# Head projections and head attention of three layers put into one phase of the kernel

**Trace summary.** The page is one execution under the profiler, slowest core; times in us unless marked ns, Lnnn a source line. Parts: engine busy times, 40 slices in busy tenths (PEclk is TensorE's granted clock), DMA queues, the critical chain, the costliest instruction groups (busy, mean ns, idle before and its releaser), DMA issues. The chain is left out here.

```text
span 2943.7 us, 39760 instructions
## 1 busy us (share of the span) xinstructions
PE 2242.6 (76%) x13814; PEld 1660.3 (56%) x13818; DVE 1797.3 (61%) x3630; ACT 1200.4 (41%) x1701; POOL 824.2 (28%) x691
## 2 busy tenths in 40 slices
PE   6499638985699638989899985799752946809992
PEld 5233328984333327878787864333242945709992
DVE  4389347875589366757575772577352755725663
ACT  2177515642177514444444432366532522304440
POOL 3100243334100213434343432000035245141114
PEclk7599769997699768999999997699876977959996
DMA  4433017733422003222222224322004521124313
GB/s 145 157 95 95 19 58 238 225 122 117 157 70 66 5 15 113 82 86 87 81 87 81 87 96 165 85 58 65 7 6 146 183 57 43 44 90 161 116 51 95
DMA packets 163098, 276.30 MB, mean 94 GB/s; under 512 B 19360, under 2 KB 99641, under 8 KB 162848
## 3 DMA queue, kind: packets, MB, share of 16 engines
q1 hardware_dynamic: 152624, 250.81, 27.0%
q0 software_dynamic: 7680, 18.52, 2.2%
q10 hardware_dynamic: 2640, 4.92, 0.7%
HBM read 206.99 MB, written 67.90 MB: 93 GB/s over the span
## 5 line engine op out<-in xcount | busy, mean ns | idle before, releaser
L830 ACT ACTIVATE att_probs<-att_ST 128x1024 f32<-128x1024 f32 x384 | 378.4, 1023 | 316.9 <-PE att_ST L720 198.9
L76 POOL TENSOR_TENSOR experts_W_low<-experts_raw,experts_W_high 128x768 fp32r<-128x768 f32 x136 | 251.0, 1847 | 437.4 <-ACT experts_W_high L2072 437.4
L813 DVE TENSOR_REDUCE att_M<-att_SA 128x1 f32<-128x512 f32 x512 | 316.5, 682 | 90.8 <-PE att_SA L705 88.7
L705 PE MATMUL att_SA<-att_Ks,att_Qs 48*128 48x512 f32 x768 | 307.3, 549 | 81.0 <-DMA att_Qs<-qparts 35.7
L76 DVE TENSOR_TENSOR experts_hid_low<-experts_full,experts_hid_high 128x512 fp32r<-128x512 f32 x136 | 244.8, 1800 | 105.6 <-ACT experts_hid_high L2077 105.6
L705 PEld LDWEIGHTS att_SA<-att_Ks,att_Qs 48*128 48x128 f32 x768 | 128.1, 205 | 260.6 <-DVE att_M L813 122.1
L76 POOL TENSOR_TENSOR matrices_W_low<-matrices_raw,matrices_W_high 128x2048 fp32r<-128x2048 f32 x29 | 133.8, 4614 | 365.6 <-ACT matrices_W_high L1730 365.6
L81 PE MATMUL experts_Y<-matrices_W_high,experts_hT_high 128*128 128x256 f32 x768 | 226.4, 295 | 1.8 <-DVE experts_hT_low L76 1.8
L83 PE MATMUL experts_Y<-matrices_W_high,experts_hT_low 128*128 128x256 f32 x768 | 214.4, 279 | 0.0
L82 PE MATMUL experts_Y<-matrices_W_low,experts_hT_high 128*128 128x256 f32 x768 | 214.3, 279 | 0.0
L757 PE MATMUL att_O<-att_probs,att_Vg 128*32 128x512 f32 x1536 | 212.0, 625 | 1.6 <-ACT att_probs L830 1.6
(11 more groups left out here) (375 smaller groups left out, 6022.5 us busy)
## 6 DMA issues: line engine op xcount, KB each, us to landing
experts_raw<-in_w_gated SPq DMA_DIRECT2D x136, 384.0 KB
matrices_raw<-in_L_ffn_w SPq DMA_DIRECT2D x32, 1024.0 KB, 6.5
att_Qs<-qparts SPq DMA_DIRECT2D x96, 192.0 KB, 3.7
matrices_raw<-in_L_ffn_W SPq DMA_DIRECT2D x16, 1024.0 KB, 7.0
att_Ks<-kparts SPq DMA_DIRECT2D x72, 200.0 KB
kparts<-proj_parts_high SPq DMA_DIRECT2D x24, 512.0 KB
qparts<-proj_parts_high SPq DMA_DIRECT2D x24, 512.0 KB
matrices_raw<-in_L_ffn_c_fc SPq DMA_DIRECT2D x8, 1024.0 KB, 6.6
```

The costliest lines, as they stand in the source:

```text
L76: return vector.tensor_tensor(pair.low, full, pair.high.bitcast(F32), ALU.subtract)
L705: nc.tensor.matmul(SA[:, slot, :], Qs[rows, g, j2, qt * P:(qt + 1) * P], Ks[rows, g, j2, :], start=True, stop=True).then_inc(sa_ready, 1)
L813: ins = nc.vector.tensor_reduce(M[:, G % 2, c:c + 1], SA[:, at % RING, :], AX.X, ALU.max)
L830: nc.scalar.activation(probs[:, kt % 2, j2], ST[:, j2], ACT.Exp).then_inc(exp_done, 1)
```

**Timings so far.**

| what | before |
|---|---|
| median of 3 runs | 2941.19 us (2936.08 to 2944.37) |
| profiled execution, its own time / its span | 2945.53 us / 2943.7 us |
| PE, DVE, ACT, POOL busy, share of the span | 76%, 61%, 41%, 28% |
| mean granted PE clock | 0.859 of full |
| maxima of layers 0 and 1 on DVE (L813) | 512, 682 ns each, 316.5 us in all |
| exponentials on ACT (L830) | 384, 1023 ns each |
| DMA over the whole span | 276.30 MB, mean 94 GB/s |

**Computes.**

```python
def heads(x, ctx, Wq, bq, Wk, bk, Wv, bv, Wo, bo, rope=False, mask=None):
    split = lambda a: a.reshape(4, 512, 16, 16).transpose(0, 2, 1, 3)
    q, k, v = split(x @ Wq.T + bq), split(ctx @ Wk.T + bk), split(ctx @ Wv.T + bv)
    if rope:                       # layer 1
        q, k = apply_rope(q, cos, sin), apply_rope(k, cos, sin)
    scores = einsum('bhqd,bhkd->bhqk', q, k) / sqrt(16)
    if mask is not None:           # layer 2
        scores = where(mask == 0, -1e9, scores)
    out = einsum('bhqk,bhkd->bhqd', softmax(scores), v)
    return out.transpose(0, 2, 1, 3).reshape(4, 512, 256) @ Wo.T + bo

x = x + heads0(layernorm(x), ctx); x = x + moe0(layernorm(x))
x = x + heads1(layernorm(x), ctx); x = x + moe1(layernorm(x))
x = x + heads2(layernorm(x), ctx); x = x + moe2(layernorm(x))
x = x + attention3(layernorm(x), ctx); x = x + moe3(layernorm(x))
```

**Change tried.** The projection phase is gone as a phase. Its work is cut into 24 items, six for a batch (keys for two halves of the heads, queries for two, values for two pairs of tiles). The attention phase begins with the 12 items of the first two batches; the other 12 follow one by one behind every third of the first 36 maximum scores. The scores' PSUM banks take the projections, and the exponentials' buffer is the ring of four slots from which the parts are stored, so no exponential starts before all parts are stored. Each part is stored once (two stores of 256 KB for an item), and the loads read it twice: four DMAs for a stack where there were two. The rows of ones that setup stored in DRAM are now set in the key stacks by POOL. In layers 0 and 2 the bias is added by ACT and not by DVE. The mask's phase comes ahead of the projections. A ring of three buffers of masked scores becomes one of two.

```diff
-        ones = ph.sb("ones", [P, S])
-        ones_set, ones_stored = ph.sem("ones_set"), ph.sem("ones_stored")
...
-                sp.wait_ge(ones_set, 1)
-                sp.dma_start(k.kparts[:, SR:SR + MR, :].rearrange("h r (c t) -> h (r c) t", t=S), ones[:]).then_inc(ones_stored, 16)
...
-def heads_project_phase(nc, k, w, layer, rope):
...
+        self.spread_all = ph.sb("spread", [P, NG, P])
+        self.spread, self.spread_src = self.spread_all[0:3 * H], io["c_spread"]
...
+def heads_attend_phase(nc, k, w, o, layer, rope, masked):
...
+        ITEMS = 6
+        FIRST = 2 * ITEMS
+        EVERY = LEAD // (B * ITEMS - FIRST)
+        SLOTS = 4
+        QK = ("k", "q")
+        scale = {"k": 1.0, "q": 1.0 if rope else DH ** -0.5}
+        bias, tabs = w.bias, w.tabs
+        full = o.raw[:].rearrange("p (i g) d -> p i (g d)", i=2)
+        other = ph.sb("other", [P, 2, S]) if rope else None
+        q_bias = ph.sb("q_bias", [P, KD])
...
+        parts = Pair(*(probs[:, i].rearrange("p a b s -> p (a b) s").bitcast(F32R) for i in range(2)))
...
-        masked_scores = ph.sb("masked_scores", [P, RING, S]) if masked else None
+        masked_scores = o.spread_all[:].rearrange("p g q -> p (g q)").bitcast(BF16).rearrange("p (i s) -> p i s", i=2)
...
-        LOADS = 16 * RT
+        LOADS = 16 * 2 * RT
...
+        def item(p):
+            b, i = divmod(p, ITEMS)
+            if i < 4:
+                return QK[i // 2], i % 2, b, 4 * b + i
+            return "v", i - 4, b, 2 * b + i - 4
+        def item_behind(n):
+            q, after = divmod(n, EVERY)
+            return FIRST + q if after == EVERY - 1 and FIRST + q < B * ITEMS else None
+        def load_stack(eng, stack, source, order, sem, b, g):
             for r in range(RT):
                 heads = slice(g * GH + r * J2, g * GH + (r + 1) * J2)
-                eng.dma_start(Qs[r * RP:r * RP + SR, g].bitcast(F32),
-                              k.qparts[heads, :, b * S:(b + 1) * S].rearrange("h r t -> r h t")).then_inc(q_loaded[g], 16)
-
-        def load_keys(eng, b, g):
-            for r in range(RT):
-                heads = slice(g * GH + r * J2, g * GH + (r + 1) * J2)
-                eng.dma_start(Ks[r * RP:r * RP + SR + MR, g].bitcast(F32),
-                              k.kparts[heads, :, b * S:(b + 1) * S].rearrange("h r t -> r h t")).then_inc(k_loaded[g], 16)
+                for row, part, n in order:
+                    eng.dma_start(stack[r * RP + row * DH:r * RP + (row + n) * DH, g].bitcast(F32),
+                                  source[heads, part * DH:(part + n) * DH, b * S:(b + 1) * S].rearrange("h r t -> r h t")
+                                  ).then_inc(sem[g], 16)
+        def load_stacks(eng, b, g):
+            for i in range(2):
+                eng.wait_ge(stored[i], 16 * 2 * (b + 1))
+            load_stack(eng, Ks, k.kparts, ((0, 0, 2), (2, 0, 1)), k_loaded, b, g)
+            for i in range(2, 4):
+                eng.wait_ge(stored[i], 16 * 2 * (b + 1))
+            load_stack(eng, Qs, k.qparts, ((0, 0, 1), (1, 0, 2)), q_loaded, b, g)
...
+                def store(s):
+                    b, i = divmod(s, SLOTS)
+                    dst = (k.kparts, k.qparts)[i // 2]
+                    heads, tokens = slice(i % 2 * 8, (i % 2 + 1) * 8), slice(b * S, (b + 1) * S)
+                    sp.wait_ge(high_ready, s + 1)
+                    sp.dma_start(dst[heads, 0:DH, tokens], parts.high[:, s % SLOTS].bitcast(F32)).then_inc(stored[s % SLOTS], 16)
+                    sp.wait_ge(low_ready, s + 1)
+                    sp.dma_start(dst[heads, DH:2 * DH, tokens], parts.low[:, s % SLOTS].bitcast(F32)).then_inc(stored[s % SLOTS], 16)
+                for s in range(SLOTS):
+                    store(s)
+                sp.wait_ge(ones_set, 1)
                 for g in range(NG):
-                    load_queries(sp, 0, g)
+                    load_stacks(sp, 0, g)
+                    store(SLOTS + 2 * g)
+                    store(SLOTS + 2 * g + 1)
                 place_maxima(0)
-                for full, src in o.loads:
-                    sp.dma_start(full[:], src).then_inc(out_needs, 16)
+                for s in range(3 * SLOTS, 4 * SLOTS):
+                    store(s)
+                for needed, src in o.loads:
+                    sp.dma_start(needed[:], src).then_inc(out_needs, 16)
...
+                    if G + 2 == NGB:
+                        sp.dma_start(o.spread, o.spread_src).then_inc(out_needs, 16)
                     if b + 1 < B:
                         sp.wait_ge(st_ready, J2 * TPB * (G + 1))
-                        load_queries(sp, b + 1, g)
-                        load_keys(sp, b + 1, g)
+                        load_stacks(sp, b + 1, g)
...
+                BANKS = 2 if rope else 4
+                def taken(p):
+                    what, m, b, i = item(p)
+                    if what == "v":
+                        pe.wait_ge(v_taken, i + 1)
+                    else:
+                        pe.wait_ge(qk_taken, i + 1)
+                def last_items(p):
+                    for i in range(p - BANKS, p):
+                        taken(i)
+                def project(p):
+                    what, m, b, i = item(p)
+                    if p >= BANKS:
+                        taken(p - BANKS)
+                    room = ST[:, p % 2] if rope else ST[:, p % 4 // 2, p % 2:p % 2 + 1]
+                    if what == "v":
+                        for half in range(2):
+                            tok = b * S + (2 * m + half) * P
+                            for kd in range(KD):
+                                mm = product(nc, room[:, 0, half * D:(half + 1) * D], k.ctxT[:, kd, tok:tok + P],
+                                             w.W["Wv"][:, kd, :], kd == 0, kd == KD - 1)
+                        mm.then_inc(v_ready, 1)
+                        return
+                    src = k.xnT if what == "q" else k.ctxT
+                    for way, name in enumerate(("W" + what, "W" + what + "_turn")[:2 if rope else 1]):
+                        for kd in range(KD):
+                            mm = product(nc, room[:, way, :], w.W[name][:, kd, m * P:(m + 1) * P],
+                                         src[:, kd, b * S:(b + 1) * S], kd == 0, kd == KD - 1)
+                    mm.then_inc(qk_ready, 1)
...
+                for p in range(FIRST):
+                    project(p)
                 for n in range(LEAD):
                     maxima_scores(n)
+                    if item_behind(n):
+                        project(item_behind(n))
+                last_items(B * ITEMS)
...
+                        if at >= 2:
+                            dve.wait_ge(sa_free, at - 1)
+                        ins = nc.vector.tensor_tensor_reduce(masked_scores[:, at % 2, :], SA[:, at % RING, :],
...
+                def turn_pairs(p):
+                    what, m, b, s = item(p)
+                    if what == "v":
+                        return
+                    if s >= 2:
+                        dve.wait_ge(low_ready, s - 1)
+                    f, o = full[:, s % 2, :], other[:, s % 2, :]
+                    dve.wait_ge(qk_ready, s + 1)
+                    nc.vector.scalar_tensor_tensor(out=f, in0=ST[:, p % 2, 0, :], scalar=bias["b" + what][:, m:m + 1],
+                                                   in1=tabs["cos" + what][:], op0=ALU.add, op1=ALU.mult).then_inc(turn_ready, 1)
+                    nc.vector.scalar_tensor_tensor(out=o, in0=ST[:, p % 2, 1, :], scalar=bias["b" + what + "_turn"][:, m:m + 1],
+                                                   in1=tabs["sin" + what][:], op0=ALU.add, op1=ALU.mult).then_inc(qk_taken, 1)
+                    dve.wait_ge(turn_ready, s + 1)
+                    dve.wait_ge(qk_taken, s + 1)
+                    nc.vector.tensor_tensor(f, f, o, ALU.add).then_inc(full_ready, 1)
...
+                    if rope and n < LEAD and item_behind(n):
+                        turn_pairs(item_behind(n))
...
+                def take(p):
+                    what, m, b, i = item(p)
+                    bank = ST[:, p % 2, 0] if rope else ST[:, p % 4 // 2, p % 2]
+                    if what == "v":
+                        act.wait_ge(v_ready, i + 1)
+                        t = b * TPB + 2 * m
+                        nc.scalar.copy(k.V[:, t:t + 2, :], bank).then_inc(v_taken, 1)
+                        return
+                    if not rope:
+                        if i >= 2:
+                            act.wait_ge(low_ready, i - 1)
+                        act.wait_ge(qk_ready, i + 1)
+                        nc.scalar.activation(full[:, i % 2, :], bank, ACT.Identity, scale=scale[what],
+                                             bias=q_bias[:, m:m + 1] if what == "q" else bias["bk"][:, m:m + 1]
+                                             ).then_inc(qk_taken, 1)
+                        act.wait_ge(qk_taken, i + 1)
+                    else:
```

(123 more changed lines are left out.)

**Outcome.** The edit saved 3.0% of the run time.

| | before | after |
|---|---|---|
| median | 2940.07 us (2936.08 to 2944.37, 4 runs) | 2851.69 us (2845.41 to 2856.05, 4 runs) |
| ratio to before | 1 | 0.9698, 95% interval 0.967 to 0.9725 |
| profiled execution, its own time / its span | 2945.53 / 2943.7 us | 2856.05 / 2854.2 us |
| mean granted PE clock | 0.859 | 0.875 |
| DMA | 276.30 MB | 262.72 MB |

What follows compares the result with a forecast made beforehand. The prediction took the kernel, where the change acts, to be bound by waiting, not by an engine. Savings of 31 + 26 + 28 + 9 + 1 = 95 us off 2941 gave 2846 us, range 2815 to 2880.

Steps and rivals of the forecast that it cites:

- It is the bytes alone: Follow-up rival: the gain is the third of stored bytes, merging adds little; two stores in the kernel before save 65 us or more.
- it is the interleaving alone: Follow-up rival: with all items ahead of the maxima, 22 us of maxima return in each layer, 2915 us or more.
- What bounds the lead: Layer 0 before the exponentials: 63 us of DMA plus 8 us round trip and issue, about 71 us for 102, 31 saved.
- Layer 1: Before layer 1's exponentials: twice the query and key products, three DVE operations per item between maxima, about 77 us, 26 saved.
- Layer 2: Before layer 2's exponentials: it keeps its mask phase, 28 us saved.
- The clock: Rest of each attention phase: unchanged but starting at full clock, some 3 us a layer, 9 us in the sum.
- Setup: Setup loses a store, saving 1 us.
- The strongest way to a slower kernel: Doubled stack loads delay maxima in SP's queue, 54 us; half-clock PE limits the lead's saving to 30: 2965 us; slower 0.03.
- Sum: Whole kernel: 31 + 26 + 28 + 9 + 1 = 95 us off 2941, about 2846 us.

**Why the prediction was right.**

**The main cause.** The kernel became 88 us faster (2940 to 2852 us) because the time from each head layer's first projection to its first exponential, in which nothing but DMA was busy for long, shrank by 32.5, 24.5 and 33.8 us, 91 us together; the rest of the program is as long as before within 3 us. Two parts of the change share it. With the new storing and loading alone, in two phases as before, the kernel took 2893 us (48 us off); with the merged phase and three parts stored, 2879 us (59 us off). Together they give 88 and not 107: both shorten the same wait, and both kernels have the ones set by POOL and key loads whose row count divides by 16, which was not measured by itself. Of the merged phase's gain 23 us hang on the items standing between maximum scores: with all items ahead of the maxima the kernel took 2875 us. There the last stores were held back in SyncE's queue, behind the placing of maxima that came later (102.8 us for 92.6 us in layer 0), so what the order of PE's work is worth apart from that queue's isn't shown. "It is the bytes alone" and "it is the interleaving alone" both fall.

**What bounds the lead: right, with some luck in the sum.** The forecast took layer 0's lead as 63 us of DMA (11.5 MB at 184 GB/s) and 8 us of round trip and issue, 71 us. It measured 69.6 us, and the last wait was for a store. The runs bear out that stores end it: 4.2 MB more of them, in as many DMAs, made the lead 83.3 us. The terms fit less well than the sum. 12.3 MB were moved from 38 to 108 us, at a mean of 176 GB/s, 199 in the last 43 us. The 184 GB/s was the mean of a stretch at whose end DMA had all but stopped; while the stores drained alone it was 208 to 213 GB/s. And PE was busy 54.5 of these 70 us, 12 of them at half clock (80 to 92 us), so the lead was not DMA's alone. In layer 1, where PE has twice the products for queries and keys, the same stores cost only 3.9 us.

**Layer 1: near.** Forecast 77 us and 26 saved, which don't fit together: of the 99.7 us from the first cast, 77 left would be 23 saved. Measured 75.2 us from the first cast (82.0 from the first product) and 24.5 saved.

**Layer 2: undersized.** I took 28 us, 3 less than in layer 0, for its mask phase. That phase (11 us before, 12 after) only moved ahead of the projections; from its first projection product layer 2 now takes 69.9 us to its first exponential, as layer 0 does, and 33.8 us went.

**The clock: this step missed.** I forecast that each attention would start at full clock and gain 3 us a layer, 9 us in all. Instead the stretch from first exponential to last output copy grew by 1.3 and 1.5 us in layers 0 and 1 and shrank by 0.3 in layer 2. The exponentials' buffer is also the ring from which the parts are stored, so ScalarE waits for the last stores (8.3 us in layer 0) and PE idles behind it, busy 1.07 of 8 us from 100 to 108 us; the granted clock is 0.50 (1.2 GHz) from 108 to 124 us, though PE is then busy 15.2 of 16 us. With a ring of its own for the parts in layer 0 the wait is gone and the kernel took 2839 us, 13 us less; by the traces 5 us of that are the wait's. The clock was at 1.00 from 105 us there, and that stretch 5.5 us shorter, but this doesn't show that the wait costs the clock: in the kernel with three parts stored PE stood still for 8 us and more before the first exponential, and the stretch took the same 184.9 us. So in all three layers of the changed kernel the clock is at 0.50 within 4 us of the first exponential, and how long it stays at half differs from trace to trace for a reason that stays open. The Trainium skill, "TensorE: Matmul & The Clock Gate", section "Part 1: The HAM clock gate (the "warmup" mystery)", says that the clock falls to 1.2 GHz when PE idles; this trace agrees as to the fall.

**Setup:** 1 us forecast, 0.2 measured (first product at 38.1 us for 38.3).

**The strongest way to a slower kernel: absent.** It was that twice the stack loads delay the maxima by 1.5 us a group, 54 us. From first exponential to last output copy the three layers together take 2.5 us more, for 48 groups. Nor does the rate of the loads matter there: with two parts stored in the kernel before, and key loads of 34 rows that moved 51 GB/s in the first batch, the three stretches take 603.7 us, for 604.8 in the kernel before. In the first loads, for which the maxima wait, the number of rows does tell: the kernel before loaded keys by 50 rows at a time, with a DMA share of 0.6, while loads of 32 and 16 rows brought 0.95.

**Sum.** Forecast 31 + 26 + 28 + 9 + 1 = 95 us; the traces have 32.5 + 24.5 + 33.8 - 2.5 + 1.2 = 89.5. Two misses, in the clock (11 us too much) and in layer 2 (6 too little), half cancelled, which is luck.

**What to carry to other kernels.**

Where a phase ends in a drain, and the next begins with loads of what was drained, price the merged form by its bytes at the rate that the trace shows, and by its engines' work, and take the larger; with 8 us for the round trip this came within 2% in layer 0 here, if by terms that were less exact. A buffer that is reused for the next step's output brings a wait for the last store (8.3 us in layer 0): give the ring room of its own where there is any. Look at what stands ahead of the last stores in the queue that issues them: here the placing of the first maxima could hold them back by 10 us. And look at the DMA share while a load is under way: shares of 0.6 and 0.1 were loads of 50 and 34 rows here.

**What the runs showed that I had not expected.**

- The count of rows bears on a load's rate: key loads with 34 rows in one DMA moved 51 GB/s at a share of 0.1, and the kernel with them took 2913 us; with 32 and 16 rows, the ones set by POOL and queries loaded ahead of keys, the share was 0.95 and the time 2893 us.
- With keys loaded from ScalarE's queue and queries from SyncE's, and 34-row loads, the first maximum came 17.8 us after the first load; with all from SyncE's queue, group by group, 11.7 us, and the kernel was 10 us faster. Queue and order changed together.
- PE can be busy for long at half clock. In layer 0 of the kernel after, a PE idle for 3.1 of 4 us was followed by 12 us of it, though no other gap followed (PE busy, PEclk, DMA share, GB/s):

```profile
76.00:80.00 4.00, 0.88 (x5) 0.84 0.85 143
80.00:84.00 4.00, 4.00 (x10) 0.50 0.61 216
84.00:88.00 4.00, 4.00 (x11) 0.50 0.67 195
88.00:92.00 4.00, 4.00 (x11) 0.50 0.61 206
92.00:96.00 4.00, 4.00 (x22) 0.95 0.52 175
```

- That gap has a cause of its own. POOL does its work in order: the split of the first maxima stands behind low parts that wait, through ScalarE's casts, for stores. First PE's own waits in the lead of layer 0 of the kernel after, then lines of its timeline there:

```profile
PE att_SA L657 <- DMA att_Qs<-qparts: 4.5, 1, 4.5
PE att_SA L642 <- POOL att_mp L873: 3.1, 1, 3.1
```

```profile
76.83 0.62 ACT L838 CAST att_probs<-heads_Wo_raw 128x512 fp32r<-128x512 f32 x1 [1.59 <-DMA qparts<-att_probs]
...
77.53 1.26 POOL L76 TENSOR_TENSOR att_probs<-heads_Wo_raw,att_probs 128x512 fp32r<-128x512 f32 x1 [1.51 <-ACT att_probs L838]
...
78.76 0.26 POOL L869 TENSOR_SCALAR att_negM<-att_M 128x16 f32<-128x16 f32 x1
...
79.65 0.40 PE L642 MATMUL att_SA<-kept_identf,att_mp 128*32 128x128 f32 x1 [3.12 <-POOL att_mp L873]
```

What another order on POOL would bring wasn't tried.
